# Moving an index chain, two loads and half of the low parts in a split-precision attention kernel on eight cores

## What was changed

In tile 0, `find(1)` moves from step 3 to step 6, and both `find` calls now follow the step's small steps. The small step Tx of tile 3 moves from step 4 to step 3. The load of `xn` block 7, on a semaphore of its own, and those of the first two weight chunks of `wv` move ahead of the first transposes of the exponentials; the wait for the split of all key blocks that stood in front of those transposes goes with them. The store of `m_d` moves from tile 1, step 5, to tile 3, step 1. The low parts of `xn` blocks 4 to 7 are made whole by VectorE; GpSimd keeps its half for blocks 0 to 3.

```diff
+    XN_SHARED = 4
-        xn_in = [sem(f"xn_in{k}") for k in range(KC)]
+        xn_in = [sem(f"xn_in{k}") for k in range(KC + 1)]
@@ small_steps
-                head = {3: "Tx", 5: "Jq"} if n > b else {4: "Tx", 6: "Jq"}
+                head = {3: "Tx", 5: "Jq"} if n > b else {3: "Tx", 6: "Jq"}
@@
+        def rows_in(g):
+            return (xn_in[KC], 16) if g == G - 1 else (xn_in[g % KC], 16 * (g // KC + 1))
         def rows_split(eng, count):
             eng.wait_ge(xn_lo, count)
-            eng.wait_ge(xn_lo_shared, count)
+            eng.wait_ge(xn_lo_shared, min(count, XN_SHARED))
@@ sync: turn_exp
                 sp.wait_ge(p_lo, k + 1)
-                if k == 0:
-                    keys_split(sp, G)
-                elif k >= NP:
+                if k >= NP:
                     sp.wait_ge(pv_done, k - NP + 1)
@@ sync: tiles
-                        if n == 0 and g < KC:
+                        if n == 0 and g < KC - 1:
                             load_x(KC + g)
...
-                        if (n, g) == (1, 5):
+                        if (n, g) == (3, 1):
                             sp.wait_ge(m_lo, KC)
                             sp.dma_start(m_d, ...)
-                        if (n, g) == (0, 2):
-                            keys_split(sp, G)
-                            load_weight(0)
-                            load_weight(1)
@@ sync, ahead of the tiles
             for g in range(4):
                 load_x(g)
+            load_x(G - 1)
+            load_weight(0)
+            load_weight(1)
             tiles(0, MAIN)
@@ gpsimd
-            for g in range(G):
+            for g in range(XN_SHARED):
                 pool.wait_ge(xn_hi, g + 1)
                 for j in range(JB // 2, JB):
                     ins = pool.tensor_tensor(xn[:, JB * g + j, 1, :], ...)
@@ scalar: xn_high
-                act.wait_ge(xn_in[g % KC], 16 * (g // KC + 1))
+                act.wait_ge(*rows_in(g))
@@ vector
             def xn_low(g):
                 dve.wait_ge(xn_hi, g + 1)
-                ts = slice(JB * g, JB * g + JB // 2)
-                dve.tensor_tensor(xn[:, ts, 1, :], xn_stage[g][:, 0:JB // 2, :], ...)
+                js = JB // 2 if g < XN_SHARED else JB
+                ts = slice(JB * g, JB * g + js)
+                dve.tensor_tensor(xn[:, ts, 1, :], xn_stage[g][:, 0:js, :], ...)
@@ vector: tiles
-                        if n == 0 and g in (1, 3):
-                            find(g // 2)
                         for step in small_steps(n, g, b, e):
                             small(step)
+                        if n == 0 and g in (1, 6):
+                            find(g // 6)
                         if n == 0 and g + 2 < G:
                             xn_low(g + 2)
```

More of the change, by code:

```diff
@@ L470, in load_x @@
                 sp.dma_start(xn_stage[g], x_n_blocks[g].rearrange("p (j d) -> p j d", j=JB)
-                             ).then_inc(xn_in[g % KC], 16)
+                             ).then_inc(rows_in(g)[0], 16)
             def load_weight(k):
@@ L1161, in xn_low @@
                 dve.wait_ge(xn_hi, g + 1)
-                ts = slice(JB * g, JB * g + JB // 2)
-                dve.tensor_tensor(xn[:, ts, 1, :], xn_stage[g][:, 0:JB // 2, :], xn[:, ts, 0, :], ALU.subtract
+                js = JB // 2 if g < XN_SHARED else JB
+                ts = slice(JB * g, JB * g + js)
+                dve.tensor_tensor(xn[:, ts, 1, :], xn_stage[g][:, 0:js, :], xn[:, ts, 0, :], ALU.subtract
                                   ).then_inc(xn_lo, 1)
```

## The program it belongs to

```python
# x: (4096, 512), adj: (4096, 4096)
q = x @ Wq.T + bq; k = x @ Wk.T + bk; v = x @ Wv.T + bv
a = q @ k.T / sqrt(512) + adj + adj
x = layernorm(x + softmax(a) @ v)                 # layer 0
f = einsum('nf,hfd->hnd', x, W)                   # layer 1, 8 heads of 64
e = leaky(f.a_self[n] + f.a_neigh[m]) + (-1e10 * (1 - adj))
x = layernorm(x + relu(softmax(e) @ f + b))
```

## The kernel as it stood

| | |
|---|---|
| Time, median of 3 runs | 426.22 us (425.31 to 426.23) |
| The profiled execution | 425.73 us, span of its slowest core (core 3) 424.1 us |
| Spans of cores 0 to 7 | 419.2, 422.1, 423.0, 424.1, 419.8, 421.2, 419.4, 422.4 us |
| TensorE busy (core 3) | 402.6 us, 95% |
| VectorE, ScalarE, GpSimd busy | 54%, 38%, 24% |
| Stretch 80 to 110 us | TensorE 25.4, VectorE 26.9 of 30 us |
| Granted TensorE clock, 110 to 115 us | 0.66 of full speed |
| Same, most of the span | 1.00 |

### One profiled run, no edit

One profiled execution on the slowest core, in us unless ns is written; L12 is line 12 of the kernel. 1 busy time (PEld: TensorE's weight loads), 2 busy tenths in 40 slices (PEclk: granted clock), 3 DMA queues, 4 the chain that ended last, 5 costly groups with the idle time before them and its releaser, 6 DMA issues.

```text
span 424.1 us, 5807 instructions; the slowest of 8 cores (419.2 to 424.1 us)
## 1 busy us (share of the span) xinstructions
PE 402.6 (95%) x2068; PEld 191.1 (45%) x2068; DVE 230.3 (54%) x512; ACT 159.7 (38%) x316; POOL 100.8 (24%) x103
## 2 busy tenths in 40 slices
PE   3999999997799999999999999999999999999992
PEld 1454444443544454444544455444444444444451
DVE  3589999989686645534422412536143423546415
ACT  4574636644463223430533042635123121544120
POOL 0002442744351212314051422214110211030111
PEclk9999999999899999999999999999999999999997
DMA  7999992599978698956776375464546363774541
GB/s 209 318 330 326 327 322 53 121 263 311 186 211 160 139 204 209 234 100 118 135 158 136 71 153 125 106 140 104 122 83 145 96 152 73 150 148 85 115 77 56
DMA packets 100629, 69.68 MB, mean 164 GB/s; under 512 B 85872, under 2 KB 86128, under 8 KB 98416
## 3 DMA queue, kind: packets, MB, share of 16 engines
q1 hardware_dynamic: 97392, 58.74, 58.5%
q0 software_dynamic: 3200, 10.49, 9.7%
HBM read 45.36 MB, written 3.15 MB: 114 GB/s over the span
## 4 chain that ended last, share of the span: by engine, by line
PE 70%; DVE 14%; DMA 7%; issue 5%; ACT 1%; SPq 1%; DVEq 0%; POOL 0%; POOLq 0%; ACTq 0%
PE O L743 29%; PE T L720 13%; PE S L720 12%; PE B L720 7%; PE A L791 4%; DMA rowT<-row 3%; DVE rows L1149 3%; DVE cidx L1116 2%; DMA x_rows<-x_n_blocks 2%; DVE cand L1111 2%; PE S L827 2%; DMA spare<-p_rows 1%; DVE p_rows L1169 1%; DMA x_rows<-wk 1%; DVE x_rows L1163 1%
## 5 line engine op out<-in xcount | busy, mean ns | idle before, releaser
L743 PE MATMUL O<-x_rows,spare 128*128 128x512 f16 x516 | 117.9, 379 | 0.4 <-DMA spare<-p_rows 0.4
L720 PE MATMUL T<-x_cols,y 128*128 128x512 f16 x384 | 87.5, 379 | 2.7 <-DVE pmax L1149 2.7
L720 PE MATMUL S<-x_cols,y 128*128 128x512 f16 x384 | 87.6, 379 | 0.8 <-DVE y L1404 0.5
L743 PEld LDWEIGHTS O<-x_rows,spare 128*128 128x128 f16 x516 | 50.4, 98 | 61.3 <-DMA spare<-p_rows 0.9
L1169 DVE TENSOR_TENSOR p_rows<-rows,p_rows 128x512 f16<-128x512 f32 x64 | 46.7, 732 | 30.8 <-ACT p_rows L905 29.2
L720 PEld LDWEIGHTS T<-x_cols,y 128*128 128x128 f16 x384 | 37.3, 98 | 47.4 <-DVE pmax L1149 3.2
L720 PEld LDWEIGHTS S<-x_cols,y 128*128 128x128 f16 x384 | 37.2, 98 | 46.9 <-issue 0.9
L743 PE MATMUL O<-x_rows,p_third 128*128 128x512 f16 x252 | 57.8, 379 | 0.0
L905 ACT ACTIVATE p_rows<-rows 128x512 f16<-128x512 f32 x64 | 40.2, 628 | 29.6 <-DMA spare<-p_rows 18.9
L931 ACT ACTIVATE rows<-rows,nbias 128x512 f32<-128x512 f32 x64 | 45.9, 717 | 3.3 <-DVE nbias L1157 3.3
L650 POOL DMA_INDIRECT rows<-adj,pick x32 | 33.5, 1048 | 51.8 <-DVE p_rows L1169 45.4
(11 more groups left out here) (155 smaller groups left out, 352.8 us busy)
## 6 DMA issues: line engine op xcount, KB each, us to landing
rows<-adj_own SPq DMA_DIRECT2D x32, 256.0 KB, 10.8
x_rows<-x_n_blocks SPq DMA_DIRECT2D x7, 1024.0 KB, 18.6
x_rows<-x_t_blocks SPq DMA_DIRECT2D x4, 1024.0 KB, 21.9
spare<-x_t_blocks SPq DMA_DIRECT2D x2, 1024.0 KB, 16.6
wv<-x_t_blocks SPq DMA_DIRECT2D x2, 1024.0 KB, 18.6
spare<-adj_own SPq DMA_DIRECT2D x8, 256.0 KB, 5.1
x_rows<-wq SPq DMA_DIRECT2D x4, 256.0 KB, 5.8
x_rows<-wk SPq DMA_DIRECT2D x4, 256.0 KB, 6.2
```

The lines of the kernel that those rows point to most:

```text
L720: mm = pe.matmul(psum, sta(a, k), mov(b, k), start=(k + a + b == 0), stop=(k == KC - 1 and a == 1))
L743: mm = pe.matmul(O[n % 2][:, :], pT[k % NP][:, a, j, :], xn[:, g * JB + j, b, :], start=(g + j + a + b == 0), stop=(g == G - 1 and j == JB ...
```

## Measured

The kernel needs nearly the same time, 0.44% less.

| | before | changed |
|---|---|---|
| Median | 426.23 us (20 runs) | 424.71 us (20 runs) |
| Ratio of the two | | 0.9956, 95% interval 0.9937 to 0.9975 |
| The profiled execution | 425.73 us | 423.09 us |
| Longest and mean core span there | 424.1, 421.4 us | 421.3, 419.7 us |

The change makes the kernel faster, by 0.44% or 1.9 us, as the ratio has it. The ratio leaves out executions in which a die ran slower, one of the changed kernel took 500.48 us, so it is not quite that of the two medians. The time lies inside the stated range; the gain is 1.9 us, where 4.7 us were forecast.

What follows compares the result with a forecast made beforehand. VectorE, nearly always busy around 85 to 115 us, keeps TensorE, which otherwise sets the end, waiting. 1.3 + 2.4 + 1.2 = 4.9 us, taken as 4.7 off 426.2: 421.5 us, 8 times in 10 between 418.8 and 424.8.

Steps and rivals of the forecast that it cites:

- the stated range: Predicted time of the changed kernel: 418.8 to 424.8 us, given 8 times in 10, around 421.5 us.
- the forecast's sum: Gain around 85 to 115 us: 1.3 (addition wait) + 2.4 (turned-row wait) + 1.2 (slow product) = 4.9 us, taken as 4.7.
- at most 6.9 us lie here: Upper limit on the path around 85 to 115 us: waits of 2.7 and 2.4 us plus 1.8 us of slow product.
- the slow product: Query product A took 4.48 us where the same 48 matmuls later take 2.68; about 1.2 of 1.8 us expected back.
- the next cores were 1 to 2 us shorter: Reason the slowest core need not gain the whole 4.9 us; 4.7 us was taken off 426.2 us.
- moving the chain gives back about 4 us: Index chain occupies VectorE from 94.6 to 98.6 us, ahead of the addition; moved to step 6, it returns about 4 us.
- The 1.3 us: Gain claimed on the score product's 2.7 us wait for the addition freeing its bank, with about 1.4 us kept as rest.
- the way to the other side: Low halves and chain hold VectorE too long; waits return at steps 6 to 9, 7 to 8 us; 428 us; slower 0.06.
- the second wait: Query product A's 2.4 us wait for its transposed row, claimed to go: row one step earlier, its transpose amid fewer loads.
- the whole low parts cost up to 1.2 us each: Price on VectorE: second halves of blocks 4 to 7, two ahead of the addition, partly paid by not sharing with GpSimd.
- a share in the turned row's wait: Moving the last x block and two weights leaves fewer loads beside the row's 6.89 us transpose, helping remove the 2.4 us wait.

## Review

### Why the forecast had the right sign and more than twice the gain

**The main cause.** The kernel gained 1.9 us (ratio 0.9956) and not 4.7 us, because the losses that the forecast took away were read from core 3, the core with the most to lose (6.8 us, against 4.3 us on the mean core), and because a wait that it put at nothing appeared. On the mean over the eight cores the change took 1.0 us from the wait of the score product T for its addition, 1.6 us from the wait of the query product A for its turned row and 0.2 us from slow products: 2.7 us, where the forecast's sum has 4.9 us. Against this stands 0.8 us of a new wait, of a score product S behind the index chain that now stands in step 6, and 0.6 us of a wait for the first turned exponentials, of which a second execution had only 0.1 us. What is left is 1.5 us (0.2 us of small waits went too), and the mean core span fell by 1.7 us. This is read from one execution of each kernel. In a second pair on another chip the mean core span fell by 1.4 us, over 14 and 9 executions, and the slowest core stood 2.2 us above the mean before and 2.1 us after: the time followed the mean core.

**That at most 6.9 us lie here: the step that was mis-sized.** The forecast summed what core 3 had lost, the slowest core of one execution: 2.7 us for the addition, 2.4 us for the turned row, 1.8 us of a slow product. The mean over the eight cores was 2.16, 1.58 and 0.58 us, 4.3 us in all, so that the forecast gain would have needed every core's loss and more. The largest miss is the slow product: 1.2 us were to come back, and 0.2 us did on the mean, since three cores had one before and two others after. On core 3 itself the sum held, apart from the new wait: 2.72 us became 1.36 us, 2.42 us became nothing, product A took 2.84 us in place of 4.48 us, a wait of 1.16 us came, and the span fell by 4.3 us. But the time is that of whichever core ends last, and after the change that is another one: in one execution the T product waited 2.0 us on core 5 and then took 4.45 us, in another it waited 3.75 us on core 4, of 423.7 us span. The forecast had seen that the next cores were 1 to 2 us shorter, and took only 0.2 us off for it. That cores 0 and 5 would end later than before was not in it at all.

**That moving the chain gives back about 4 us, of which 1.3 us count at T: half right.** The 1.3 us were about right, partly by luck: the T wait fell by 1.4 us on core 3 and by 1.0 us on the mean, but in a second execution of the changed kernel on another chip, its mean was 1.72 us, only 0.4 us under the 2.16 us of before. The 4 us were too many. Put back in step 3, the chain took 2.5 us and not 4.0 us, because GpSimd no longer worked beside it (two of its operations took 0.23 and 0.17 us in place of 0.95 and 1.00 us), and 1.0 us of the 2.5 us VectorE would have spent on waiting; it cost 1.5 to 1.7 us at T. And splitting tile 3's row in step 3, which the forecast counts only as a gain, puts a wait of ScalarE in front of the high part of block 5: 2.9 to 5.0 us in one execution, up to 8.0 us in another, for the gathered row. With that split back in step 4 the T wait was 0.27 us on one of four cores and 0 on the others.

**What the chain costs in step 6: the missed term.** The forecast's sum puts it at nothing; it stands only in the way to the other side, with the low parts, at 7 to 8 us. It costs 0.8 to 0.9 us on the mean, at an S product at about 121 us. That the chain is what costs it is shown by two runs: with the chain back in step 3 this wait was there on no core, and with the chain left out it was there on none either. When T was relieved by the row in step 4, this wait was 1.4 us on the mean of cores 0 to 3, where the changed kernel has 0.9 and 1.2 us, and that kernel took 0.9967 of before, no less than the change whole. I read this as one order of work on VectorE: a saving at the first wait brings TensorE earlier to the second. The two waits together with the chain itself stand for about 1.65 us: with the second chain left out and the row back in step 4 they fell to 0.4 us and nothing, and the kernel took 0.9923 of the kernel before, beside 0.9962 for the changed kernel on the same chip. The forecast had itself left 1.4 us standing at T; only the part at S was missing from it.

**That the second wait, of A for its turned row, goes: right, with both reasons able to do it.** The forecast gave two reasons, the earlier row and the loads out of its way. Product A waited on no core. It also waited on none with the loads put back and the row early, and on none with the row back in step 4 and the loads early. Each of the two removes it, so together they are not worth two.

**That the whole low parts cost up to 1.2 us each, partly paid by not sharing with GpSimd: too high, and their gain was missed.** A whole low part took 2.29 us in place of 1.23 us. But beside GpSimd, as with the chain in step 6 and all blocks shared again, the split of the exponentials behind it took 1.56 us, and without it 0.69 us: 2.98 against 2.79 us, a price of 0.2 us. Only where the kernel before had GpSimd idle in that moment, behind the chain on core 3, was the price 1.1 us. The Trainium skill says of this in "SBUF — State Buffer", under "SBUF: two separate sides", that VectorE and GpSimd share one pair of ports under an exclusive lock, and that an instruction of VectorE with two SBUF inputs contends for it with a GpSimd instruction that reads SBUF. By that rule this subtraction, with two SBUF inputs, waits out a GpSimd subtraction; the trace agrees, 1.56 us beside one and 0.69 us without. The larger effect is on the pace: a block is split every 5.1 us and not every 5.86 us, and TensorE passes a step in 5.18 us. With GpSimd sharing all blocks again the kernel took 1.0042 of before, 0.9% more than the change whole, and the first score of tile 3 waited 2.4 us on each of cores 0 to 3. So this part, priced as a cost, is one of three without which the kernel was no faster than before; the others are the loads (1.0047) and the chain's new place (0.9996).

**The loads: right that they should move, wrong about why.** I gave them a share in the turned row's wait. Put back, they did not bring that wait back, but the kernel took 1.0047 of before (0.9999 to 1.0095): ScalarE waited 6.2 us for the last block, and the copies of product A stood behind it, so that the first score of tile 3 waited up to 3.1 us on the cores with the full clock. In the kernel before, with the same late loads, only one core waited there (0.68 us); on cores 2 and 3 its product A started 3.7 us later than with the loads put back, which would hide most of such a wait. That is read from the traces and was not tried.

**What stays open.** How the 1.65 us part between the index chain and the row's place was not separated, nor how much of them hangs on tile 1 gathering other rows there. What the new S wait alone costs in time was not measured. The move of the `m_d` store was tried by no run. That the changed kernel waited 0.6 us for its first turned exponentials in one execution and 0.1 us in another I take for scatter; it was not tried further. Even without the chain the kernel stood at 0.9923 (0.9896 to 0.9950), where the forecast would have been 0.9890: that rest fits the sum taken from core 3, but no run shows it by itself.

### What to carry to other kernels

On several cores, add up the waits of every core before pricing a stretch: the slowest core of one profile is likely to be one with much to lose, and after the change another will be slowest. Before pricing what an operation gives back, look whether another engine made it longer where it stands: the same chain took 4.0 us in one place and 2.5 us once GpSimd was idle. Before moving an operation earlier on an engine that works in order, ask what it waits for there: a gather that was long landed one step later may hold everything behind it. Where two engines share a job per step, compare the pace of the chain per step with the step of the bounding engine; it can be faster to give the whole job to one of them.

### What the runs showed of the hardware

- A VectorE subtraction of 128x512 with two SBUF inputs took 0.69 us alone and 1.56 us beside GpSimd's subtraction. GpSimd's pair of subtractions took 3.76 us beside VectorE's large subtractions (all blocks shared) and 2.28 us beside the small operations of the index chain (kernel before).
- Small operations are held too: two of 128x8 took 0.95 and 1.00 us beside GpSimd's pair, on core 3 of the kernel before, and 0.23 and 0.17 us with GpSimd idle.
- After an idle time of TensorE of 2.04, 2.42, 3.69 and 3.75 us, 12 matmuls took 4.45, 4.45, 5.30 and 4.25 us in place of 2.76 us, in two executions of the changed kernel; on the core of the last of these the granted clock was 0.69 of full speed from 105 to 110 us. In the kernel before, the same product was slow after one idle time of 2.72 us (4.38 us), and not after two others of 2.72 us and one of 2.97 us. Such a loss can nearly double that of the wait, and comes on some cores only.
- A gather of 128 rows of 2 KB took 6.6 to 11.7 us from its issue to the operation that waited for it, beside the loads of 1 MB blocks.
